# Layer one's gate network: its 3x3 convolution on four column strips of TensorE, its last layer on four row strips

## The diff under test

Pixels of c2 are taken in four quarters of 256 (8 rows of the image). Quarter q of the output goes to PSUM partitions 32q to 32q+31, columns 0 to 255, on column strip q of TensorE. The tanh and the two VectorE passes behind it then work on 128 partitions x 256 columns in place of 32 x 1024. c3's weights are laid down four times on 128 partitions, and its quarter q contracts the 32 partitions of row strip q and writes all 128 output partitions, columns 256q to 256q+255. Its quarters are issued in the order 0, 2, 1, 3, and the second two wait for the end of the first two.

```diff
-                    linear(n, job, [wc2[0:3 * F, dy] for dy in range(3)],
-                           [s1[:, dy:dy + H].rearrange("p y x -> p (y x)") for dy in range(3)], rows=F)
+                    slots.wait_free(pe, n, job)
+                    for dy in range(3):
+                        for q in range(P // F):
+                            own = s1[:, dy + q * QUARTER // W:dy + (q + 1) * QUARTER // W].rearrange("p y x -> p (y x)")
+                            mm = pe.matmul(slots.tile(job)[q * F:(q + 1) * F, 0:QUARTER], wc2[0:3 * F, dy], own,
+                                           start=dy == 0, stop=dy == 2, tile_position=(0, q * F))
+                    mm.then_inc(slots.full_sem(job), 1)
...
-                    linear(n, job, [wc3], [uu[0:F]])
+                    slots.wait_free(pe, n, job)
+                    for q in (0, 2, 1, 3):
+                        own = slice(q * F, (q + 1) * F)
+                        if q == 1:
+                            pe.wait_ge(first_quarters.sem, first_quarters.at(n, 2))
+                        mm = pe.matmul(slots.tile(job)[:, q * QUARTER:(q + 1) * QUARTER], wc3[own], uu[own, 0:QUARTER],
+                                       start=True, stop=True, tile_position=(q * F, 0))
+                        mm.then_inc(slots.full_sem(job) if q == 3 else first_quarters.sem, 1)
...
-                    tanh(n, "c2", F, 1, front_acts.sem)
+                    tanh(n, "c2", P, QUARTER, 1, front_acts.sem)
...
-                    half_linear(n, "u2", "c2", F, c2_b)
-                    front_step(dve.scalar_tensor_tensor(out=uu[0:F], in0=th[0:F], scalar=1.0, in1=uu[0:F], op0=ALU.add, op1=ALU.mult))
+                    half_linear(n, "u2", "c2", P, QUARTER, c2_b)
+                    t2, u2 = th[:, 0:QUARTER], uu[:, 0:QUARTER]
+                    front_step(dve.scalar_tensor_tensor(out=u2, in0=t2, scalar=1.0, in1=u2, op0=ALU.add, op1=ALU.mult))
...
-         padded(sa_w2.transpose(3, 1, 2, 0).reshape(3 * f, 3 * f)), padded(np.tile(sa_w3[0, :, 0, 0][:, None], (1, P)))]
+         padded(sa_w2.transpose(3, 1, 2, 0).reshape(3 * f, 3 * f)), np.tile(sa_w3[0, :, 0, 0][:, None], (P // f, P))]
```

More of the change, by code:

```diff
@@ L19 @@
 HALF = 512
+QUARTER = 256
 NHALF = N // HALF
@@ L314, in layer0 @@
         wc2 = weights(3, F)
-        wc3 = weights(1, P)[0:F, 0]
+        wc3 = weights(1, P)[:, 0]
         assert at == w0.shape[1]
@@ L374, in layer0 @@
         padded = sig("padded", 2)
+        first_quarters = sig("first_quarters", 3)
         ones_set = sig("ones_set", 2)
@@ L648, in first_norm, with tanh @@
                     affine(0, n, x, x0, c, front_acts)
-            def tanh(n, job, rows, bias, sem):
+            def tanh(n, job, rows, cols, bias, sem):
                 slots.wait_full(act, n, job)
-                act.activation(th[0:rows], slots.tile(job)[0:rows], ACT.Tanh, scale=0.5, bias=hvec[0:rows, bias:bias + 1]).then_inc(sem, 1)
+                act.activation(th[0:rows, 0:cols], slots.tile(job)[0:rows, 0:cols], ACT.Tanh, scale=0.5, bias=hvec[0:rows, bias:bias + 1]).then_inc(sem, 1)
             def gate_net(n, layer):
                 if layer == 1:
-                    tanh(n, "c1", 3 * F, 0, front_acts.sem)
+                    tanh(n, "c1", 3 * F, N, 0, front_acts.sem)
                 elif layer == 2:
                     act.wait_ge(front_vecs.sem, front_vecs.done(n, "s1_2"))
-                    tanh(n, "c2", F, 1, front_acts.sem)
+                    tanh(n, "c2", P, QUARTER, 1, front_acts.sem)
                 else:
                     act.wait_ge(front_vecs.sem, front_vecs.done(n, "s2"))
-                    tanh(n, "c3", P, 2, slots.free_sem("c3"))
+                    tanh(n, "c3", P, N, 2, slots.free_sem("c3"))
             def hi(n, job):
@@ L1037, in norms, with half_linear @@
                     front_step(dve.tensor_scalar(sh[:, c], x0[:, c], small[1][:, GN_SCALE, c:c + 1], small[1][:, GN_SHIFT, c:c + 1], ALU.mult, ALU.add))
-            def half_linear(n, name, job, rows, bias):
-                front_step(dve.tensor_scalar(uu[0:rows], slots.tile(job)[0:rows], bias[0:rows], 0.5, ALU.add, ALU.mult))
+            def half_linear(n, name, job, rows, cols, bias):
+                front_step(dve.tensor_scalar(uu[0:rows, 0:cols], slots.tile(job)[0:rows, 0:cols], bias[0:rows], 0.5, ALU.add, ALU.mult))
                 dve.wait_ge(front_vecs.sem, front_vecs.done(n, name))
@@ L1048, in gate_net @@
                 if layer == 1:
-                    half_linear(n, "u1", "c1", 3 * F, c1_b)
+                    half_linear(n, "u1", "c1", 3 * F, N, c1_b)
                     dve.wait_ge(padded.sem, padded.at(n, 2))
@@ L2477, in pack0 @@
          rows(np.concatenate([wq0, wq1]).T), rows(ff_w1.T), rows(np.tile(sa_w1[:, :, 0, 0].T, (1, 3))),
-         padded(sa_w2.transpose(3, 1, 2, 0).reshape(3 * f, 3 * f)), padded(np.tile(sa_w3[0, :, 0, 0][:, None], (1, P)))]
+         padded(sa_w2.transpose(3, 1, 2, 0).reshape(3 * f, 3 * f)), np.tile(sa_w3[0, :, 0, 0][:, None], (P // f, P))]
     vectors = [columns(a) for a in (pre_g, pre_b, norm_g, norm_b, post_g, post_b, ff_b1, ff_b2, out_b)]
-    vectors += [padded(np.tile(sa_b1, 3)[:, None]), padded(sa_b2[:, None]), np.tile(sa_b3[None], (P, 1))]
+    vectors += [padded(np.tile(sa_b1, 3)[:, None]), np.tile(sa_b2[:, None], (P // f, 1)), np.tile(sa_b3[None], (P, 1))]
     return np.concatenate(w, 1), np.concatenate([rows(ff_w2), rows(out_w.T)], 1), np.concatenate(vectors, 1)
```

## The computation

```python
x = group_norm(hidden_states, pre_g, pre_b) + pos_emb
s1 = silu(conv2d(x, sa_w1, sa_b1, 0))             # 1x1, 256 -> 32 channels
s2 = silu(conv2d(s1, sa_w2, sa_b2, 1))            # 3x3, 32 -> 32 channels
spatial_weights = sigmoid(conv2d(s2, sa_w3, sa_b3, 0))   # 1x1, 32 -> 1
spatial_enhanced = x * spatial_weights
...
qm = msh @ wqm.T        # msh is spatial_enhanced; the queries of two heads of 128 channels
```

## Baseline

| | us |
|---|---|
| median of 3 runs | 3974.86 (3970.86 to 3977.18) |
| the profiled execution | 3966.97 |
| its span | 3965.3 |
| PE (TensorE) busy | 3430.2, 87% |
| DVE (VectorE) busy | 2445.4, 62% |
| ACT (ScalarE) busy | 1410.5, 36% |
| POOL (GpSimd) busy | 1471.6, 37% |
| mean granted TensorE clock | 0.943 of full speed |

### One profiled run, no edit

How to read it: one execution, slowest core, us unless ns; L and a number is a source line. 1 busy time by engine, 2 the same in 40 slices (tenths; PEclk the granted TensorE clock), 3 DMA queues, 4 the chain that set the end, 5 groups by cost and what they waited for, 6 DMA issues and landing times. The chain is left out here.

```text
span 3965.3 us, 40164 instructions
## 1 busy us (share of the span) xinstructions
PE 3430.2 (87%) x13616; PEld 2025.6 (51%) x13616; DVE 2445.4 (62%) x2174; ACT 1410.5 (36%) x1487; POOL 1471.6 (37%) x701
## 2 busy tenths in 40 slices
PE   5899899899899889899899996999999699387876
PEld 2444444444444444444444453777777588265654
DVE  2756756756756666656656653777777533466766
ACT  1352452452442442442442442222222122244443
POOL 1453452452452452452452461233332200133334
PEclk8999999999999999999999997999999799598988
DMA  2431432432432432432422421000000200201000
GB/s 83 100 98 52 109 91 55 105 91 57 104 91 61 106 84 63 107 82 69 102 81 74 96 70 44 22 32 21 21 21 32 100 1 1 111 22 43 21 32 32
DMA packets 66203, 256.42 MB, mean 65 GB/s; under 512 B 10848, under 2 KB 11872, under 8 KB 58592
## 3 DMA queue, kind: packets, MB, share of 16 engines
q1 hardware_dynamic: 50016, 170.15, 13.7%
q0 software_dynamic: 16000, 83.89, 10.2%
HBM read 48.21 MB, written 33.55 MB: 21 GB/s over the span
## 5 line engine op out<-in xcount | busy, mean ns | idle before, releaser
L1074 DVE TENSOR_REDUCE l_mcol<-l_slot 128x1 f32<-128x1024 f32 x640 | 770.3, 1222 | 456.0 <-PE l_slot L773 450.6
L773 PE MATMUL l_slot<-l_stack 96*128 96x512 f32 (+2 forms) x2304 | 757.8, 452 | 91.0 <-ACT l_probs L633 51.5
L633 ACT ACTIVATE l_probs<-l_slot 128x1024 f32<-128x1024 f32 x640 | 630.5, 1022 | 572.7 <-PE l_slot L773 296.9
L528 POOL TENSOR_TENSOR l_sums<-l_sums,l_probs 128x1024 f32<-128x1024 f32 x256 | 656.0, 2563 | 184.3 <-ACT l_probs L633 175.4
L773 PEld LDWEIGHTS l_slot<-l_stack 96*128 96x128 f32 (+2 forms) x2304 | 411.3, 197 | 515.7 <-ACT l_probs L633 195.4
L911 PE MATMUL l_out<-l_probs,l_v 128*128 128x512 f32 x512 | 251.4, 617 | 29.1 <-ACT l_probs L633 29.1
L868 PE MATMUL l_out<-l_probs,l_v 128*32 128x512 f32 x2048 | 275.5, 613 | 0.0
L902 PE MATMUL l_slot<-l_stack 128*128 128x512 f32 x768 | 260.3, 447 | 0.0
L528 POOL TENSOR_TENSOR l_sums<-l_probs 128x1024 f32<-128x1024 f32 x48 | 114.1, 2377 | 242.6 <-ACT l_probs L633 213.3
L547 POOL TENSOR_TENSOR l_qm_km<-l_qm_km,l_combined 128x1024 fp32r<-128x1024 f32 x32 | 75.3, 2353 | 343.6 <-ACT l_combined L680 343.6
L2194 POOL TENSOR_TENSOR l_sum<-l_sum,l_probs 128x1024 f32<-128x1024 f32 x48 | 120.3, 2507 | 211.6 <-ACT l_probs_hi L2253 211.6
(11 more groups left out here) (275 smaller groups left out, 6169.3 us busy)
## 6 DMA issues: line engine op xcount, KB each, us to landing
l_stack<-l_probs SPq DMA_DIRECT2D x384, 128.0 KB, 2.7
l_sums<-l_probs POOLq DMA_DIRECT2D x48, 1024.0 KB, 7.1
l_x<-x SPq DMA_DIRECT2D x32, 1024.0 KB, 4.9
l_sums<-l_probs POOLq DMA_DIRECT2D x48, 512.0 KB, 4.6
l_stack<-l_combined SPq DMA_DIRECT2D x16, 1024.0 KB, 6.2
l_stack<-l_qm_km SPq DMA_DIRECT2D x16, 1024.0 KB, 4.6
l_sums<-l_probs SPq DMA_DIRECT2D x8, 1024.0 KB, 5.1
l_combined<-x SPq DMA_DIRECT2D x8, 1024.0 KB, 6.1
```

Source lines behind the costliest of these rows:

```text
L528: pool.tensor_tensor(dst, dst if t > 1 else pr[:, tile_at[hd, 0] % RING], pr[:, tile_at[hd, t] % RING], ALU.add)\
L633: act.activation(pr[:, e % RING], slots.tile(f"s_{hd}_{t}")[:], ACT.Exp, scale=scale).then_inc(exped.sem, 1)
L773: mm = pe.matmul(out, l, r[:, h * HALF:(h + 1) * HALF], start=i == 0, stop=i == len(left) - 1)
L1074: dve.tensor_reduce(mcol[:, i, t:t + 1], slots.tile(job)[:], AX.X, ALU.max).then_inc(slots.free_sem(job), 1)
```

## Expected

The prediction took TensorE to bound layer0's 128-channel head stage, where the next image's gate network is threaded in. Seven loop images at 4.2 us (29 us) plus 6 us in the first image gave 35 us less: 3939 us, between 3922 and 3960.

## Measured

Change in run time: -1.2%.

The changed kernel takes 3926.81 us (median of 4 runs, 3920.6 to 3929.27), against 3974.86 for the kernel before in the same comparison (median of three runs, 3970.86 to 3977.18). The ratio is 0.9878, 95% interval 0.9859 to 0.9898: 40 to 56 us less. A fourth run of the kernel before took 6686 us; it is disturbed and left out of the median and the ratio. The forecast was 3939 us, 3922 to 3960.

What follows compares the result with a forecast made beforehand.

Steps and rivals of the forecast that it cites:

- The main cause: 128-channel head stage of layer0: TensorE bounds it, so shorter TensorE holds save 4.2 us per loop image, 29 us for seven.
- ScalarE's and VectorE's savings: Loop images, head stage of layer0: the ScalarE and VectorE time saved is hidden behind TensorE; no gain credited.
- The strips run at once: 3x3 convolution in the loop: products on four strips overlap, about 1.5 us in place of 5.3, 3.8 us less.
- The milder miss: Convolution: strips of 256 columns are paced by their issue, which halves the gain; no chance of its own given.
- The last layer: Last layer of the gate network, loop images: two pairs of row strips with a wait between, 1.5 us, 0.4 less.
- The first image: First image's gate network, nothing beside it: convolution down about 6 us, three passes 0.8 to 0.9 each, net 6 us.
- The pay-back by the clock: First image: the clock rises later relative to the work and keeps following products slow for a few us.
- the sum itself: Whole kernel: 29 us from seven loop images and 6 us from the first image make 35 us less.
- The forecast's way to a slower end: Row strips don't overlap, overheads eat the convolution's gain, changed rhythm lowers the clock behind: about 3985 us; chance of slower 0.03.

## Review

### Why the prediction was right, and where it missed

**The main cause held.** In the loop the convolution's hold on TensorE fell from 5.27 to 1.43 us and the last layer's from 1.91 to 1.43, 4.32 us per image and 30.2 us for seven, in a stretch where TensorE is busy 12.00 of 12.00 us. That is the larger part of the 48 us between the medians. With the convolution's strip products issued four times over, its hold was 5.32 us and the kernel was back at the time of before (ratio 1.0, 0.9991 to 1.001), although all else of the change was in place. That it came back in full is in part chance: its longer holds explain some 30 of its 45 us, and its VectorE additions, of which more below, took 20 us more in the seven images.

**ScalarE's and VectorE's savings are hidden in the loop.** The prediction said so. With the tanh and both VectorE passes at 1024 columns again in the loop, the kernel took 3924.48 us, as short as the changed one (0.9891 of before against 0.9878, within each other's intervals).

**The strips run at once.** The prediction took this from the value product of the small heads, eight 512-column records in 1.06 us, and put the convolution at three times 0.45. Measured: 1.43 us. The milder miss that it named, strips of 256 columns paced by their issue, didn't come: records of four strips start 6 or 7 ns apart, and the next on the same strip 216 ns later. It depends on the order. With the same products issued strip by strip the convolution took 2.80 us and the kernel 3941.58, 0.9933 of before (0.9916 to 0.995). The Trainium skill, TensorEngine Tiling (Array Packing), section Tiling Modes, says of the strips that "Tiles operate independently"; the trace agrees for neighbouring records, and the 2.80 us show that issue order bounds it.

**The last layer** was put at 1.5 us and takes 1.43, the drain between its two pairs included. It is the small term, 3.4 us of 30.2, and no run changed it alone. The same page of the Trainium skill, in Restrictions and Gotchas, says that row tiles can't write one PSUM bank at the same time; the kernel's order (quarters 0 and 2, a wait, then 1 and 3) keeps to it, and no run here tried another.

**The first image** was put at 6 us net: the convolution 6 us shorter, the tanh and the two VectorE passes 0.8 to 0.9 each, less a few us for a clock that rises late. Measured: the convolution went from 8.62 to 2.79 us, the three passes together from 3.58 to 1.38, 0.7 each, and from the convolution to the next image product it takes 8.3 us less. At the first exp 4.9 us of that are left. Sign and size held, and so did the shares of the engines. The pay-back by the clock held in this trace, where the stretch up to the exp has 3.2 us more at the low clock and takes 3.8 us longer; it is no fixed cost, as the kernel with the wide passes, the same code up to there, kept 8.3 us.

**The step that failed is the sum itself.** The forecast added up its terms to 35 us and so put the rest of the program at nothing. The trace has 35.1 us for these terms (30.2 and 4.9), the two profiled executions are 42.3 us apart and the medians 48. The measured time lies 5 us inside the stated range by an effect for which the forecast had no term. What was missing is that this program's untouched parts change their length with what runs beside or before them. Shown by two kernels whose loop is that of before, instruction for instruction in its work: with the new form in the first image alone the kernel was 16 to 29 us faster where its start-up gave 7.3, and with the first image's convolution issued twice over the kernel was at most 1 us slower by the interval, though the start took 4.5 us more.

One part is TensorE's clock. The forecast's way to a slower end named it, a changed rhythm that lowers the granted clock in the stages behind, and it came with the other sign: the low-clock time in the seven loop images fell from 139.9 to 126.3 us. What that costs can be read inside the kernel before: of two loop images with the same records, one has 6.8 us more at the low clock and is 3.5 us longer, and the lag arises inside the low stretches: in the first of them TensorE never waits, and the same six records take 3.60 us in place of 1.80. The Trainium skill, TensorE: Matmul & The Clock Gate, section Terms, prices such time the same way, as the throttled time times one minus the granted share; the trace agrees, 3.4 us by that rule against the 3.5 measured. For the change as a whole half of the 13.6 us is 6.8, beside the 6.4 us that the loop gave above its direct saving, but the other kernels show that the clock isn't the only part.

The second part is VectorE beside GpSimd. Five additions into the softmax sums take 8.6 to 9.5 us per image in most images and 11.0 to 15.1 in some, by how they fall against GpSimd's additions. In the changed kernel the last image is such a one, 15.1 us against 9.3, and TensorE waits 3.2 us more for the maxima behind them there; that image took 6.5 us longer than before. The Trainium skill, GPSIMD Engine Reference, section Specifications, says that GpSimd shares its SBUF interfaces with VectorE and that VectorE instructions with two SBUF inputs contend; these additions have two, and the trace agrees: 3.43 us beside GpSimd, 1.22 alone.

**What stays open.** Why a given start leads to a given pattern wasn't found; the patterns can be read afterwards, not forecast. The 3.5 us in the three later layers stay unexplained. They have 265.7 us at the low clock before and 258.8 after, but that doesn't settle it: with the first image's convolution issued twice over these layers have 255.5 us at the low clock and take 1532.0 us, as long as before. And single traces stand behind the split into stretches, while the times of whole kernels rest on repeated runs.

### What to carry to other kernels

Narrow products in a stretch that TensorE bounds are worth putting on strips, even with a quarter of the columns in each: here 3.84 us an image for the 32 output columns, and 0.48 for the 32 contracted rows, where the strips had to go in two pairs. The hold from the first record to the next product says beforehand what there is to save. Issue neighbouring products to different strips: the same products strip by strip cost twice as much here. Put a term for rhythm into the range of a long pipelined kernel: before crediting or blaming an edit for a few tenths of a per cent, look at the spread of the lengths of equal images in the trace (here 293.6 to 297.0 us), and test a part alone, since an edit can move the time by more than its own part (16 to 29 us here, where the start-up gave 7.3).

### What the runs showed of the hardware that was not expected

- TensorE starts records of another strip past ones that wait for their own, but only past three here: issued strip by strip, each strip began 0.46 us after the one before it, where four strips issued in turn begin within 0.02 us.
- A later start need not give a later end: 4.5 us more before the loop, and the whole kernel at 0.9987 (0.9972 to 1.0002) of before.
- The same image of the same kernel takes 293.6 or 297.0 us with 17.1 or 23.9 us of it at the low clock.
- A VectorE addition of 128 x 1024 f32 takes 1.22 us alone and up to 4.12 us beside GpSimd's additions in the kernel before; which of the two it is repeats from image to image in one kernel and alternates in another.
